# Value products of three head pairs in slots of one PSUM region, with four output turns in place of sixteen

### Which function is being tuned?

```python
B, S, D, H = (2, 1024, 128, 16); DH = D // H          # 8
q = (x @ Wq + bq).reshape(b, s, h, dh)                # k and v alike
scores = jnp.einsum('bihd,bjhd->bhij', q, k) * scale * lam[None, :, None, None]
attn = jax.nn.softmax(scores, axis=-1)
out = jnp.einsum('bhij,bjhd->bihd', attn, v)
mean = out.mean(axis=(1, 3), keepdims=True)           # over all tokens of a head
var = out.var(axis=(1, 3), keepdims=True)
normed = (out - mean) * jax.lax.rsqrt(var + EPS) * gn_w + gn_b
y = normed.reshape(b, s, d) @ Wo + bo
```

### What does the change do?

Pairs 0 to 5 get a slot s = 0, 1, 2 of nine rows each: the staged values (the matmul's 32 weight columns) hold pair p's 8 values and its column of ones at columns 9s to 9s+8 and zeros elsewhere. The value products of units 0 to 5 (three pairs, both query halves) then accumulate into the same region of bank 6, those of units 6 to 11 in bank 7; pairs 6 and 7 (units 12 to 15) use slot 0 and half a bank each. The 32-row blocks of the region are now (query parity tile h, head) in place of (key tile parity, head), so no two parts have to be added. `raw`, `o_turn`, `o_copy` and the normalisation run only after units 5, 11, 14 and 15; after 14 and 15 VectorE normalises straight from PSUM. A step now does the value products of one key tile, 4 matmuls of 256 columns as before, whose exponentials are read as two runs of 128. Staging the values takes six copies on ScalarE in place of two, and the columns of ones take three memsets on GpSimd in place of one. The host reorders the columns of Wv and bv to match.

```diff
+V_LAG = 3
+V_SLOT = [p % 3 if p < 6 else 0 for p in range(PAIRS)]
+V_ORDER = [p for s in range(3) for p in range(PAIRS) if V_SLOT[p] == s]
+SLOT_PAIRS = [sum(V_SLOT[p] == s for p in range(PAIRS)) for s in range(3)]
+SLOT_FIRST = [sum(SLOT_PAIRS[:s]) for s in range(3)]
+OUT_BANK = [6] * 6 + [7] * 6 + [6, 7, 6, 7]
+OUT_HALF = [u % 2 for u in range(12)] + [0, 0, 1, 1]
+OUT_START = (0, 6, 12, 13, 14, 15)
+TURNS = (5, 11, 14, 15)
+TURN_BANK_OF = (6, 7, 6, 7)
...
-                g.tensor_tensor(o_sum[:], o_split[:, :, 0, :, :], o_split[:, :, 1, :, :], ALU.add).then_inc(z["o_sum"], 1)
-                g.wait_ge(z["o_inv"], u + 1)
-                g.tensor_tensor(o_all[:, 4 * qc:4 * qc + 4, pair, :, :], o_sum[:, :, :, 0:DH],
-                                o_inv[:].broadcast_to([P, 4, 2, DH]), ALU.mult).then_inc(z["o_all"], 1)
+                for s in range(3):
+                    at = (DH + 1) * s
+                    g.tensor_tensor(o_all[:, :, 3 * n + s, :, :], o_split[:, :, at:at + DH].rearrange("p (t a) c -> p t a c", a=2),
+                                    o_inv[:, :, s:s + 1].rearrange("p (t a) c -> p t a c", a=2).broadcast_to([P, TILES, 2, DH]), ALU.mult).then_inc(z["o_all"], 1)
...
-                nc.scalar.copy(v_stage[:, 4 * m:4 * m + 4, :, 0:DH], ps[:, O_BANK + m, :].rearrange("p (t h d) -> p t h d", t=4, h=H)).then_inc(z["v_sb"], 1)
+                for s in range(3):
+                    heads = slice(2 * SLOT_FIRST[s], 2 * (SLOT_FIRST[s] + SLOT_PAIRS[s]))
+                    at = (DH + 1) * s
+                    nc.scalar.copy(v_stage[:, 4 * m:4 * m + 4, heads, at:at + DH],
+                                   ps[:, O_BANK + m, :].rearrange("p (t h d) -> p t h d", t=4, h=H)[:, :, heads, :]).then_inc(z["v_sb"], 1)
...
-                if 0 < u < UNITS - 1:
+                if u - 1 in TURNS[0:2]:
                     extras.setdefault(TILES * u + RAW_AT, []).append((raw, u - 1))
                     extras.setdefault(TILES * u + O_COPY_AT, []).append((o_copy, u - 1))
...
+            def normalise(u):
+                n, qc = TURNS.index(u), u % 2
+                v.wait_ge(z["oT_ps"], n + 1)
+                v.wait_ge(z["o_all"], 6)
+                turned = ps[:, TURN_BANK_OF[n], :].rearrange("p (x c) -> p x c", c=32)
+                v.reciprocal(o_inv[:, :, 0:1], turned[:, :, DH:DH + 1]).then_inc(z["o_last"], 1)
...
+                    v.tensor_tensor(o_all[:, 4 * qc:4 * qc + 4, 6 + r, :, :], turned[:, x, 0:DH].rearrange("p (t a) c -> p t a c", a=2),
+                                    o_inv[:, x, 0:1].rearrange("p (t a) c -> p t a c", a=2).broadcast_to([P, 4, 2, DH]), ALU.mult).then_inc(z["o_last"], 1)
...
-            def values(j, h):
-                u, first = divmod(2 * j, TILES)
-                at = slice(256 * h, 256 * h + 256)
-                pe.wait_ge(z["e_done"], 2 * j + 2)
...
-                for kt in (first, first + 1):
-                    for a in range(2):
-                        row = 64 * (kt % 2) + 32 * a
-                        m = mm(ps[row:row + 32, O_BANK + u % 2, at], v_stage[:, kt, 2 * (u // 2) + a, :], e_ring[:, (TILES * u + kt) % E_RING, a, at],
-                               start=(first == 0 and h == 0), stop=(first == TILES - 2), skip_group_check=True)
+            def values(i):
+                u, kt = divmod(i, TILES)
+                pair = u // 2
+                pe.wait_ge(z["e_done"], i + 1)
...
+                bank, at = OUT_BANK[u], 256 * OUT_HALF[u]
+                for h in range(2):
+                    for a in range(2):
+                        row = 64 * h + 32 * a
+                        e = e_ring[:, i % E_RING, a, :].rearrange("p (t h q) -> p t h q", t=2, h=2)[:, :, h, :]
+                        m = mm(ps[row:row + 32, bank, at:at + 256].rearrange("p (t q) -> p t q", t=2), v_stage[:, kt, 2 * V_ORDER.index(pair) + a, :], e,
+                               start=(kt == 0 and u in OUT_START), stop=(kt == TILES - 1), skip_group_check=True)
+                m.then_inc(z["pv_done"], 1)
...
-                if u and kt in (O_TURN_AT, O_TURN_AT + 1):
-                    o_turn(u - 1, kt - O_TURN_AT)
+                if u - 1 in TURNS and kt in (O_TURN_AT, O_TURN_AT + 1):
+                    o_turn(TURNS.index(u - 1), kt - O_TURN_AT)
...
+        "w_attn": np.stack([inputs["L0_attn_" + w][:, v_columns] if w == "Wv" else inputs["L0_attn_" + w] for w in ("Wk", "Wq", "Wv", "Wo")], axis=1),
```

More of the change, by code:

```diff
@@ L44 @@
 RAW_AT, SHIFT_AT, O_TURN_AT, O_COPY_AT, INVERT_AT = 2, 4, 5, 6, 8
+V_LAG = 3
[6 more added lines that the diff above has]
+OUT_START = (0, 6, 12, 13, 14, 15)
+SHIFT_BANK = [6] + [13 - OUT_BANK[u - 1] for u in range(1, UNITS)]
+SHIFT_COLS = 256
+TURNS = (5, 11, 14, 15)
+TURN_BANK_OF = (6, 7, 6, 7)
 LOAD_FROM, LOADS, PREPARE_FROM, PREPARE = 1, 3, 5, 4
@@ L100, in differential_attention @@
         o_raw = sb("o_raw", [P, 512])
-        o_split = sb("o_split", [P, 4, 2, 2, DH + 1])
-        o_sum = sb("o_sum", [P, 4, 2, DH + 1])
-        o_inv = sb("o_inv", [P, 4, 2, 1])
+        o_split = sb("o_split", [P, 16, 32])
+        o_inv = sb("o_inv", [P, 16, 3])
         o_all = sb("o_all", [P, TILES, PAIRS, 2, DH])
@@ L133, in differential_attention @@
                  "dve_c proj_ps q32 part0 rest part1 parts0 parts1 parts2 parts3  parts_out picked_ps picked stacks_ld0 stacks_ld1 stacks_ld2 vps v_sb vst "
-                 "m_ready m_read k_minus m_over m_helped final shift16_done shiftT_ps shiftT_sb shift_ld s_ready e_done pv_done o_raw_done oT_ps o_read o_sum o_inv o_all o_last "
+                 "m_ready m_read k_minus m_over m_helped final shift16_done shiftT_ps shiftT_sb shift_ld s_ready e_done pv_done o_raw_done oT_ps o_read o_inv o_all o_last "
                  "gn_T gn_mv_done gn_mm gn_second_done gn_var_done gn_pow gn_norm normT_done y_ps y_add ln_st ln_ag y_ln ln_pow h_done").split()
@@ L231, in _ @@
             g.wait_ge(z["vst"], 1)
-            g.memset(v_stage[:, :, :, DH:DH + 1], 1.0).then_inc(z["vst"], 1)
+            for s in range(3):
+                heads = slice(2 * SLOT_FIRST[s], 2 * (SLOT_FIRST[s] + SLOT_PAIRS[s]))
+                one = (DH + 1) * s + DH
+                g.memset(v_stage[:, :, heads, one:one + 1], 1.0).then_inc(z["vst"], 1)
             g.memset(neg_half[:], -0.5).then_inc(z["vst"], 1)
@@ L245, in normalise @@
             def normalise(u):
[L247 to L250, removed]
-                g.tensor_tensor(o_sum[:], o_split[:, :, 0, :, :], o_split[:, :, 1, :, :], ALU.add).then_inc(z["o_sum"], 1)
-                g.wait_ge(z["o_inv"], u + 1)
-                g.tensor_tensor(o_all[:, 4 * qc:4 * qc + 4, pair, :, :], o_sum[:, :, :, 0:DH],
-                                o_inv[:].broadcast_to([P, 4, 2, DH]), ALU.mult).then_inc(z["o_all"], 1)
+                n = TURNS.index(u)
+                g.wait_ge(z["o_inv"], n + 1)
+                for s in range(3):
+                    at = (DH + 1) * s
+                    g.tensor_tensor(o_all[:, :, 3 * n + s, :, :], o_split[:, :, at:at + DH].rearrange("p (t a) c -> p t a c", a=2),
+                                    o_inv[:, :, s:s + 1].rearrange("p (t a) c -> p t a c", a=2).broadcast_to([P, TILES, 2, DH]), ALU.mult).then_inc(z["o_all"], 1)
             def steps():
@@ L264, in _ @@
                     shift(u + 1)
-                if u:
+                if u - 1 in TURNS[0:2]:
                     normalise(u - 1)
@@ L331, in stage_values @@
             def stage_values(m):
-                act.wait_ge(z["vst"], 2)
+                act.wait_ge(z["vst"], 4)
                 act.wait_ge(z["vps"], m + 1)
-                nc.scalar.copy(v_stage[:, 4 * m:4 * m + 4, :, 0:DH], ps[:, O_BANK + m, :].rearrange("p (t h d) -> p t h d", t=4, h=H)).then_inc(z["v_sb"], 1)
+                for s in range(3):
+                    heads = slice(2 * SLOT_FIRST[s], 2 * (SLOT_FIRST[s] + SLOT_PAIRS[s]))
+                    at = (DH + 1) * s
+                    nc.scalar.copy(v_stage[:, 4 * m:4 * m + 4, heads, at:at + DH],
+                                   ps[:, O_BANK + m, :].rearrange("p (t h d) -> p t h d", t=4, h=H)[:, :, heads, :]).then_inc(z["v_sb"], 1)
             def exceed(n):
@@ L346, in shift_out @@
                     act.wait_ge(z["shift_ld"], 32 * u)
-                nc.scalar.copy(shiftT[:], ps[0:16, O_BANK + u % 2, 0:64].bitcast(BF16)).then_inc(z["shiftT_sb"], 1)
+                nc.scalar.copy(shiftT[:], ps[0:16, SHIFT_BANK[u], SHIFT_COLS:SHIFT_COLS + 64].bitcast(BF16)).then_inc(z["shiftT_sb"], 1)
             def raw(u):
[L350 to L353, removed]
-            def o_copy(u):
[L356 to L360, removed]
+                n = TURNS.index(u)
+                act.wait_ge(z["pv_done"], TILES * (u + 1))
+                if n:
+                    act.wait_ge(z["oT_ps"], n)
+                nc.scalar.copy(o_raw[:], ps[:, TURN_BANK_OF[n], :]).then_inc(z["o_raw_done"], 1)
+            def o_copy(u):
+                n = TURNS.index(u)
```

(95 more changed lines are left out.)

### Where does the old version spend its time?

How to read it: one execution, slowest core, us unless ns; L and a number is a source line. 1 busy time by engine, 2 the same in 40 slices (tenths; PEclk the granted TensorE clock), 3 DMA queues, 4 the chain that set the end, 5 groups by cost and what they waited for, 6 DMA issues and landing times. The chain is left out here.

```text
span 319.6 us, 6652 instructions; the slowest of 8 cores (315.1 to 319.6 us)
## 1 busy us (share of the span) xinstructions
PE 295.3 (92%) x2395; PEld 141.6 (44%) x2403; DVE 247.0 (77%) x434; ACT 223.1 (70%) x394; POOL 113.1 (35%) x177
## 2 busy tenths in 40 slices
PE   4999999999999999999999999789879998899992
PEld 2434233333332333233323322446568765789982
DVE  0546998998899999998999911457999773999964
ACT  2566588887888788878887899013466852898761
POOL 2600000010004323431443140035476531599972
PEclk9899999999999999999999999879998999999998
DMA  5183214343231000000000000007700000073000
GB/s 133 41 267 106 86 30 135 97 125 101 59 116 26 5 1 3 2 1 3 1 2 2 4 3 0 2 0 177 218 0 2 2 0 2 1 200 99 0 2 16
DMA packets 19404, 16.51 MB, mean 52 GB/s; under 512 B 3064, under 2 KB 17288, under 8 KB 19272
## 3 DMA queue, kind: packets, MB, share of 16 engines
q1 hardware_dynamic: 18268, 15.63, 16.8%
q10 hardware_dynamic: 1104, 0.46, 0.7%
HBM read 12.74 MB, written 3.28 MB: 50 GB/s over the span
## 5 line engine op out<-in xcount | busy, mean ns | idle before, releaser
L381 ACT ACTIVATE e_ring<-ps 128x1024 f32<-128x1024 f32 x128 | 130.2, 1028 | 26.4 <-PE ps L648 24.0
L485 DVE TENSOR_REDUCE neg_parts<-ps 128x2 f32<-128x1024 f32 x114 | 135.7, 1219 | 10.8 <-PE ps L630 10.3
L664 PE MATMUL ps<-e_ring,v_stage 128*32 128x256 f32 x1024 | 81.4, 391 | 0.0
L630 PE MATMUL ps<-k_stack,q_stack 48*128 48x512 bf16 x256 | 49.6, 384 | 1.3 <-ACT m_over L341 0.4
L648 PE MATMUL ps<-q_stack,k_stack 50*128 50x512 bf16 x256 | 49.7, 386 | 0.5 <-DMA q_stack<-shiftT 0.2
L648 PEld LDWEIGHTS ps<-q_stack,k_stack 50*128 50x128 bf16 x256 | 12.2, 92 | 51.9 <-issue 30.7
L664 PEld LDWEIGHTS ps<-e_ring,v_stage 128*32 128x32 f32 x1024 | 20.3, 108 | 31.7 <-issue 30.1
L251 POOL TENSOR_TENSOR o_sum<-o_split 128x72 f32<-128x72 f32 x15 | 4.7, 316 | 79.8 <-ACT o_split L360 72.9
L1413 POOL TENSOR_TENSOR act_lo<-act,act_hi 128x256 fp32r<-128x256 f32 x30 | 23.5, 806 | 2.2 <-ACT act_hi L1442 2.2
L630 PEld LDWEIGHTS ps<-k_stack,q_stack 48*128 48x128 bf16 x256 | 12.5, 93 | 23.2 <-ACT e_ring L381 9.6
L582 PE MATMUL ps<-warm 128*128 128x512 bf16 x62 | 19.9, 443 | 1.3 <-DVE warm L399 1.2
(11 more groups left out here) (238 smaller groups left out, 528.4 us busy)
## 6 DMA issues: line engine op xcount, KB each, us to landing
qk_rows<-parts SPq DMA_DIRECT2D x24, 128.0 KB, 2.0
w_raw<-in_L_ffn_W_up SPq DMA_DIRECT2D x6, 512.0 KB, 6.8
w_raw<-in_L_ffn_W_down SPq DMA_DIRECT2D x6, 256.0 KB, 7.1
k_stack<-qk_rows SPq DMA_DIRECT2D x14, 96.0 KB
q_stack<-qk_rows SPq DMA_DIRECT2D x14, 96.0 KB
parts<-in_L_ffn_W_up SPq DMA_DIRECT2D x4, 256.0 KB, 3.4
w_qkv<-in_L_ffn_qkv_w SPq DMA_DIRECT2D x3, 256.0 KB, 3.8
expert_sel<-in_expert_sel SPq DMA_DIRECT2D x1, 768.0 KB, 6.8
```

The lines of the kernel that those rows point to most:

```text
L381: nc.scalar.activation(e_ring[:, i % E_RING], slot(S_ITEM[i]), ACT.Exp).then_inc(z["e_done"], 1)
L485: v.tensor_reduce(neg_parts[:].rearrange("p r t c a -> p (r t c) a")[:, at, :], slot(M_ITEM[b]), AX.X, ALU.max, negate=True).then_inc(z["m ...
L630: m = mm(slot(item)[:, a, :], q_stack[rows, pair, q0:q0 + P], k_stack[rows, pair, 512 * c:512 * c + 512], start=True, stop=not less)
L664: m = mm(ps[row:row + 32, O_BANK + u % 2, at], v_stage[:, kt, 2 * (u // 2) + a, :], e_ring[:, (TILES * u + kt) % E_RING, a, at], start=(fi ...
```

### How long did it take before?

| what | before |
|---|---|
| time, median of 3 (lowest to highest) | 320.45 us (320.23 to 321.6) |
| the profiled execution: time, and span of its slowest core | 321.38 us, 319.6 us |
| PE busy | 295.3 us (92%) |
| DVE busy | 247.0 us (77%) |
| ACT busy | 223.1 us (70%) |
| POOL busy | 113.1 us (35%) |
| L485 reductions on DVE | 135.7 us, 114 of 1219 ns |
| L381 exponentials on ACT | 130.2 us, 128 of 1028 ns |
| L664 value products on PE | 81.4 us, 1024 of 391 ns |
| L673 output turns on PE | 13.6 us, 64 of 296 ns |

### What was expected?

TensorE and VectorE were taken to pace units in turn, with VectorE the limit once turns go. 320.45 - 7.2 - 0.7 gave 312.5 us, raised to 312.9 us for small stops; range 310.6 to 316.6 us.

### Faster or slower?

The edit saved 3.0% of the run time.

| what | before | after |
|---|---|---|
| time, median of 4 runs (lowest to highest) | 321.02 us (320.23 to 321.65) | 311.43 us (310.21 to 312.13) |
| ratio after / before | | 0.970, 95% interval 0.965 to 0.974 |
| span of the slowest core, profiled execution | 319.6 us | 310.3 us |

What follows compares the result with a forecast made beforehand.

Steps and rivals of the forecast that it cites:

- Each turn holds TensorE for 0.74 us a unit, in a loop that TensorE and VectorE pace.: While maxima are reduced, TensorE and VectorE alternately set the 10.66 us unit; two half turns hold TensorE 0.37 us each.
- Without turns VectorE becomes the limit, at about 10.0 us a unit.: Units without turns: eight reductions of 1.18 us plus 0.60 us minimum on VectorE, against at most 9.92 us on TensorE.
- The unit of before takes 10.66 us.: Unit length before the change, read from successive half turns starting at 146.73 and 157.39 us.
- Eleven units save 0.65 us each, 7.2 us.: In the stretch with maxima, eleven of thirteen turns go, each unit falling from 10.66 to about 10.0 us.
- TensorE and VectorE are nearly level, and 0.4 us is lost to small stops.: Units without turns: near-equal engine loads cause small stops, lifting the forecast from 312.5 to 312.9 us.
- The two units that keep a turn cost nothing new.: Units 6 and 12 keep their turns; the forecast gave them no saving and no added cost.
- In the last steps 0.7 us more.: Last 14 steps, without maxima: one more turn goes, saving 0.74 us at most, with its two ScalarE copies.
- The smaller copies at the start and the shorter chain after the last unit cancel.: Value staging near the start costs something, the chain after the last unit gives something back; net effect taken as zero.
- The matmuls of a step cost what they did.: Each step's matmuls keep their number and width, so no cost was counted.
- the strongest way to a slower kernel: TensorE's step 0.15 us longer over 128 steps, adding 19 us, giving about 325 us; slower by over 0.5%: chance 0.05.

### Why was the prediction right in its cause and its sign, and which steps missed?

The forecast was 312.9 us (310.6 to 316.6) from 320.45 us; measured were 311.43 us, against 321.02 us for the kernel before in the same runs, 9.6 us less. The main cause is the one forecast: 12 of the 16 output turns no longer take TensorE's time. With four transposes put back in eleven of the units that lost theirs, and nothing else, the kernel took 319.62 us, so that 8.2 to 8.7 us came back; a unit grew by 0.76 us, to 10.50 us. With ScalarE's two copies put back alone it took 312.15 us and a unit 9.80 us.

- *Each turn holds TensorE for 0.74 us a unit, in a loop that TensorE and VectorE pace.* Right for TensorE: 0.76 us a unit came back with the transposes. The rest of a unit of before, 9.80 us of 10.56, was within 0.1 us of the 9.73 us that TensorE alone sets after the change, so VectorE paced little of it.
- *Without turns VectorE becomes the limit, at about 10.0 us a unit.* Wrong, and the step that kept the sum small. A unit took 9.73 us and TensorE stayed the limit: with the reductions cut by an eighth (1219 to 1090 ns) the unit stayed at 9.68 and 9.77 us. With the value products about halved, at full clock, a unit fell to 9.13 us: VectorE had no gap, its reductions started 1.13 us apart, and TensorE waited for them. That is VectorE's own limit, 0.6 us under TensorE's. Two numbers had made it 10.0. The 1.18 us for a reduction was 2.36 us for two, halved; but each of the two lasts 1.22 us, so the second started 1.14 us after the first: their durations overlap, and the starts give the pace. And the 0.60 us for the final minimum came from one of the three longest instances of fourteen (0.62 to 0.68 us); seven take 0.15 to 0.17 us.
- *The unit of before takes 10.66 us.* True of the one that was read, but the average of the ten that lost their turn was 10.56 us. The first unit of before, which has nothing to turn yet, took 9.68 us: that row alone would have given the length after the change, where the sum of the parts gave 10.0.
- *Eleven units save 0.65 us each, 7.2 us.* Ten saved 0.83 us each, 8.3 us (0.76 us of it came back with the transposes, 0.06 us with the copies), and the eleventh, which runs into the stretch without maxima, 1.3 us (0.76 us of it came back with its transposes): 9.6 us where 7.2 stood, mis-sized by the step above.
- *TensorE and VectorE are nearly level, and 0.4 us is lost to small stops.* Nothing shows such a loss: the units without a turn take 9.68 and 9.77 us throughout, and TensorE is busy 9.96 of 10 us in them.
- *The two units that keep a turn cost nothing new.* Missed: they took 11.34 and 11.19 us against 10.47 and 10.64 before, 1.4 us given back. GpSimd's larger normalisation waits 7.93 us for the inverse, and with the preparation behind it the next unit's shift values come late, so TensorE stands idle 0.79 and 0.63 us. With this preparation moved out of these two places the units took 10.48 us, and the kernel 309.66 us against 310.92 us for the changed kernel beside it.
- *In the last steps 0.7 us more.* Measured 0.8 us.
- *The smaller copies at the start and the shorter chain after the last unit cancel.* They do not: the copies cost nothing that shows, and after the last unit 0.7 us went. The three copies for each half of the values take 0.71 us together where one took 0.58 us. On the two slowest cores the first copy started 0.87 us later than before (28.85 us for 27.98) and the first transpose of the shift values, behind the last copy, again 0.87 us later (32.51 us for 31.64), so the copies added nothing. The first scores came 0.56 us later, less than the 2.4 to 2.7 us by which the cores of one execution differ there.
- *The matmuls of a step cost what they did.* Right: 81.4 us for 1024 in both, 391 ns each. So the strongest way to a slower kernel, a longer step because the exponentials are read as two separate runs of 128 columns, did not come.

The range held because the two misses go opposite ways: 2.4 us more saved in the units (9.6 for 7.2 us) and 1.4 us given back in the two that keep a turn. That is luck: with the first alone the forecast would have been 310.5 us, just under its range.

### What carries over to other kernels?

Before adding up what a loop would cost without a part, look for an iteration that lacks this part already, such as the first or the last: here it stood in the trace, at 9.68 us. An engine that is busy 97% of a stretch (VectorE, 9.79 of 10 us after the change) need not be its limit; its need is read where it runs unhindered, from the starts of several instructions in a row (1.13 us apart here), and neither from their durations (1.22 us) nor from the closest two (1.08 us). When small work is gathered into a few large pieces, look at what stands behind each piece in its engine's queue: here 3 us of unrelated work between a normalisation and a value that TensorE waits for gave back 1.3 to 1.6 us.

### What did the runs show of the hardware that was not expected?

A matmul loop with a little slack can lose the clock. With the value products about halved, one core stayed at full clock and reached a span of 297.0 us, while another fell from a granted clock of 1.00 to 0.50 (the 1.2 GHz level of 1.2 and 2.4) right after a stretch in which TensorE was busy 9.55 of 11 us, stayed there for about 60 us, and had a span of 320.8 us. Three more of the eight cores fell within 2 us behind the same unit. Compared over the same work, the unit with its first output turn, the core that kept its clock was busy exactly as long as the one that fell, 9.49 of 11.15 us, so busy time alone does not tell which core falls. The longest time in which TensorE stood idle in that unit was 0.98 us. The Trainium skill, on the page "TensorE: Matmul & The Clock Gate", section "What's actually happening", says that a hardware monitor sets the clock by how busy the array has been lately; that the fall came just behind the stretch where TensorE was busy least agrees with it, but no run here shows what decides between the two cores.

VectorE's minimum of two small SBUF operands took 0.15 to 0.68 us in the kernel before, and where it was long (0.24 us or more, seven of fourteen) it ended 0.01 to 0.02 us after an operation of GpSimd. Two cases of the kernel before, timeline of the slowest core:

```profile
100.95 0.73 POOL L859 TENSOR_TENSOR w_qkv_lo<-w_qkv,w_qkv_hi 128x256 fp32r<-128x256 f32 x1
101.16 0.54 DVE L452 TENSOR_TENSOR neg_top<-neg_parts 128x8 f32<-128x8 f32 x1
...
153.43 1.00 POOL L1291 TENSOR_TENSOR pre_lo<-parts,pre_hi 128x384 fp32r<-128x384 f32 x1
```

GpSimd's operations end at 101.68 and 154.43 us, the minima (the second starts at 153.78 us and is 0.68 us long) at 101.70 and 154.46 us. After the change GpSimd mostly waits for that minimum instead, and all fourteen take 0.16 or 0.17 us. The Trainium skill states this on the page "SBUF — State Buffer", section "Who interferes with whom": a VectorE instruction with two SBUF inputs contends with a GpSimd instruction that reads SBUF, and the later one waits for the other to end. This trace agrees, to 0.03 us, in both cases. The three units with a minimum over 0.6 us took 10.64 to 10.66 us, 0.1 us more than the others.
